# Rotating the first batch's queries and keys in two halves of tokens, with 18 filler matmuls in place of 28

**Trace summary.** How to read it: one execution, slowest core, us unless ns; L and a number is a source line. 1 busy time by engine, 2 the same in 40 slices (tenths; PEclk the granted TensorE clock), 3 DMA queues, 4 the chain that set the end, 5 groups by cost and what they waited for, 6 DMA issues and landing times.

```text
span 1070.3 us, 19748 instructions
## 1 busy us (share of the span) xinstructions
PE 1030.2 (96%) x7205; PEld 570.0 (53%) x7205; DVE 904.9 (85%) x1827; ACT 713.6 (67%) x1040; POOL 502.5 (47%) x756
## 2 busy tenths in 40 slices
PE   8998999999999999999999999999999999999997
PEld 6644445454555545554555545455555545455567
DVE  4977789898998989899898989989898988989167
ACT  3156677676767767776767767776676767676652
POOL 7532113845167533846146551865238361623325
PEclk9999999999999999999999999999999999999999
DMA  4002300031002300032001400023000410000000
GB/s 186 2 22 34 54 2 12 26 77 17 22 22 31 65 3 22 22 69 30 16 8 38 78 2 22 21 43 55 1 22 5 80 16 22 2 8 16 2 20 22
DMA packets 21138, 32.58 MB, mean 30 GB/s; under 512 B 3312, under 2 KB 12656, under 8 KB 20656
## 3 DMA queue, kind: packets, MB, share of 16 engines
q1 hardware_dynamic: 20896, 31.17, 14.0%
q10 hardware_dynamic: 144, 0.13, 0.0%
HBM read 12.29 MB, written 4.19 MB: 15 GB/s over the span
## 4 chain that ended last, share of the span: by engine, by line
PE 77%; ACT 16%; issue 3%; DVE 2%; DMA 1%; POOL 0%; SPq 0%; ACTq 0%; POOLq 0%; DVEq 0%
PE ps_s L643 21%; ACT prob L945 14%; PE ps_o L659 13%; PE ma L763 10%; PE ma L751 7%; PE ma L752 5%; PE ma L753 5%; PE mb L704 3%; PE ma L737 3%; PE ps_m L629 2%; PE mb L719 1%; PE ma L608 1%; PE mb L688 1%; PE mb L675 1%; PE mb L725 1%
## 5 line engine op out<-in xcount | busy, mean ns | idle before, releaser
L1119 DVE TENSOR_REDUCE row_max<-ps_m 128x1 f32<-128x512 f32 x1024 | 661.0, 683 | 99.6 <-PE ps_m L629 96.4
L945 ACT ACTIVATE prob<-ps_s 128x1024 f32<-128x1024 f32 x512 | 525.4, 1026 | 265.4 <-PE ps_s L643 255.5
L643 PE MATMUL ps_s<-q_stack,k_stack 26*128 26x512 f32 x1024 | 265.1, 494 | 27.3 <-ACT prob L945 19.5
L659 PE MATMUL ps_o<-prob,v_aug 128*32 128x512 f32 x2048 | 272.7, 605 | 0.0
L643 PEld LDWEIGHTS ps_s<-q_stack,k_stack 26*128 26x128 f32 x1024 | 103.5, 181 | 305.1 <-ACT prob L945 249.0
L629 PE MATMUL ps_m<-k_stack,q_stack 24*128 24x512 f32 x1024 | 256.8, 494 | 1.0 <-DVE row_max L1119 0.6
L751 PE MATMUL ma<-feat_rest,wgu_sb 128*128 128x256 f32 x472 | 144.8, 307 | 0.0
L752 PE MATMUL ma<-feat_high,wgu_sb 128*128 128x256 f32 x472 | 132.4, 281 | 0.0
L753 PE MATMUL ma<-feat_high,wgu_sb 128*128 128x256 f32 x472 | 132.1, 280 | 0.0
L763 PE MATMUL ma<-wd_sb,hid 128*128 128x256 f32 x448 | 115.4, 395 | 0.0
L751 PEld LDWEIGHTS ma<-feat_rest,wgu_sb 128*128 128x128 f32 x472 | 88.7, 188 | 29.3 <-DVE hid L1163 19.8
(11 more groups left out here) (200 smaller groups left out, 1231.4 us busy)
## 6 DMA issues: line engine op xcount, KB each, us to landing
q_stack<-feat_hi SPq DMA_DIRECT2D x112, 64.0 KB
xT_sb<-in_xT SPq DMA_DIRECT2D x8, 512.0 KB, 3.7
xr<-in_x SPq DMA_DIRECT2D x16, 256.0 KB, 2.9
out<-xr SPq DMA_DIRECT2D x15, 256.0 KB, 2.2
q_stack<-feat_lo SPq DMA_DIRECT2D x56, 64.0 KB
k_stack<-feat_hi SPq DMA_DIRECT2D x56, 32.0 KB
prob<-in_wg SPq DMA_DIRECT2D x1, 1024.0 KB, 7.3
prob<-in_wu SPq DMA_DIRECT2D x1, 1024.0 KB, 9.3
```

Of the source, the lines that this page charges most:

```text
L643: mm = nc.tensor.matmul(ps_s[:, n % 2, :], k_stack[b.parity][rows, g // GROUPS, kt * P:(kt + 1) * P], q_stack[b.parity][rows, place:place ...
L659: mm = nc.tensor.matmul(ps_o[32 * at:32 * at + 32, :], v_aug[b.parity][:, kt, g, :], prob[:, (4 * quad + i) % 8, :], start=(quad % 8 == 0) ...
L945: nc.scalar.activation(prob[:, at:at + 2, :], ps_s[:, :, :], ACT.Exp, scale=SCALE).then_inc(exp_done, 1)
L1119: nc.vector.tensor_reduce(row_max[:, q % 2, qt % 2, g, place % 4:place % 4 + 1], ps_m[:, max_bank(b, n), :], AX.X, ALU.max).then_inc(maxed, 1)
```

**Starting point.**

| | before |
|---|---|
| median of 3 runs | 1070.07 us (1070.05 to 1070.69) |
| profiled execution, its own time | 1072.1 us |
| profiled execution, span | 1070.3 us |
| PE busy | 1030.2 us (96%) |
| DVE busy | 904.9 us (85%) |
| ACT busy | 713.6 us (67%) |
| POOL busy | 502.5 us (47%) |
| DVE's rotation of Q0 | 14.14 to 17.54 us of the span |
| POOL's rotation of K0 | 14.12 to 16.99 us |
| POOL's rotation of Q1 | 17.62 to 21.32 us |
| first row maximum on DVE starts | 23.29 us |
| first exponential on ACT starts | 56.93 us |

**Reference program.**

```python
q = (x @ Wq.T).reshape(B, S, N_HEADS, HEAD_DIM).transpose(0, 2, 1, 3)      # B = 8, S = 512, 32 heads of 8
k = (x @ Wk.T).reshape(B, S, N_KV_HEADS, HEAD_DIM).transpose(0, 2, 1, 3)   # 8 heads of 8
...
q = q * cos + _rotate_half(q) * sin
k = k * cos + _rotate_half(k) * sin
...
scores = jnp.einsum('bhqd,bhkd->bhqk', q, k) * scale
attn = jax.nn.softmax(scores, axis=-1)
out = jnp.einsum('bhqk,bhkd->bhqd', attn, v)
...
x = _layernorm(x + attention(x))
x = _layernorm(x + ffn(x))
```

**Modification.** The rotation takes a slice of token tiles. VectorE rotates Q0, and GpSimd K0, in two halves: tiles 0 and 1 once two tiles are copied, tiles 2 and 3 once all four are. That is eight operations of half the size on each of the two engines, where there were four. Q1 stays in one piece, behind the whole of Q0. The counts that TensorE waits for follow. The fillers between the projections and the transposes are 18, not 28.

```diff
-FILL_START, FILL_QKV, FILL_FEATURES, FILL_WAIT, FILL_MAX, FILL_KEY = 20, 28, 6, 4, 5, 6
+FILL_START, FILL_QKV, FILL_FEATURES, FILL_WAIT, FILL_MAX, FILL_KEY = 20, 18, 6, 4, 5, 6
...
-        def rotate(eng, ops, chunk, done, n):
+        def rotate(eng, ops, chunk, done, n, toks=slice(0, TT)):
             off, w = ROPE_CHUNKS[chunk]
-            q = qk[:, :, off:off + w].rearrange("p t (d h) -> p t d h", d=HD)
+            q = qk[:, toks, off:off + w].rearrange("p t (d h) -> p t d h", d=HD)
             heads = w // HD
-            s = rot_s[chunk // 2][:, :, 0:w].rearrange("p t (d h) -> p t d h", d=HD)
-            c_ = cos_sb[:].unsqueeze(3).broadcast_to([P, TT, HD, heads])
-            s_ = sin_sb[:].unsqueeze(3).broadcast_to([P, TT, HD, heads])
+            s = rot_s[chunk // 2][:, toks, 0:w].rearrange("p t (d h) -> p t d h", d=HD)
+            tiles = toks.stop - toks.start
+            c_ = cos_sb[:, toks].unsqueeze(3).broadcast_to([P, tiles, HD, heads])
+            s_ = sin_sb[:, toks].unsqueeze(3).broadcast_to([P, tiles, HD, heads])
...
                     if b.first == 0 and u == Q0:
-                        pe.wait_ge(first_q_step, 3)
+                        pe.wait_ge(first_q_step, 6)
                     elif b.first == 0:
-                        pe.wait_ge(first_k_step, 3 if u == K0 else 6)
+                        pe.wait_ge(first_k_step, 6 if u == K0 else 9)
...
-                    dve.wait_ge(mb_read, mb_count(step, "qkv3"))
-                    rotate(dve, nc.vector, 0, first_q_step, 0)
+                    for half in range(2):
+                        dve.wait_ge(mb_read, 2 * half + 2)
+                        rotate(dve, nc.vector, 0, first_q_step, 3 * half, slice(2 * half, 2 * half + 2))
...
-                    pool.wait_ge(mb_read, mb_count(step, "qkv3"))
-                    rotate(pool, nc.gpsimd, 2, first_k_step, 0)
-                    pool.wait_ge(first_q_step, 3)
-                    rotate(pool, nc.gpsimd, 1, first_k_step, 3)
+                    for half in range(2):
+                        pool.wait_ge(mb_read, 2 * half + 2)
+                        rotate(pool, nc.gpsimd, 2, first_k_step, 3 * half, slice(2 * half, 2 * half + 2))
+                    pool.wait_ge(first_q_step, 6)
+                    rotate(pool, nc.gpsimd, 1, first_k_step, 6)
```

**Forecast.** The prediction took the serial chain of fourth copy, Q0 rotation and transposes to bound the pipeline's fill. Ending the rotation 1.25 us earlier gave 1070.07 - 1.25 = 1068.8 us, range 1067.8 to 1070.1 us.

**Outcome.** The kernel needs nearly the same time, 0.22% less.

| | before | after |
|---|---|---|
| median | 1070.32 us (22 runs, lowest 1070.00) | 1068.38 us (22 runs, lowest 1067.86) |
| ratio of after to before | | 0.9978, 95% interval 0.9968 to 0.9988 |
| profiled execution, its own time | 1072.1 us | 1068.61 us |
| profiled execution, span | 1070.3 us | 1066.8 us |
| PE / DVE / ACT / POOL busy | 1030.2 / 904.9 / 713.6 / 502.5 us | 1028.8 / 905.2 / 713.6 / 502.3 us |

The change makes the kernel 1.94 us faster by the medians. Medians are over all executions, while the ratio of the kernel with whole rotations and 18 fillers leaves out its four slowest of 12. The argument there rests on the timelines, and the medians are given beside them.

What follows compares the result with a forecast made beforehand.

Steps and rivals of the forecast that it cites:

- What bounds the stretch: Pipeline fill: fourth tile's copy, VectorE's Q0 rotation and transposes run serially; the 1.25 us shift arrives whole at the end.
- the keys' rotation on GpSimd: Pipeline fill: K0's rotation shrinks like Q0's on VectorE and stays the earlier of the two.
- The fillers: Ahead of the transposes: 18 end between 15.4 and 15.8 us, costing none; 28 would cost about half a microsecond.
- The length of the second half: VectorE's Q0 rotation behind the fourth copy: starts at 14.14 us, ends near 16.3 instead of 17.54, 1.25 us less.
- The line: VectorE's rotation operations: 0.67 us at 256 elements and 1.00 at 512 give about 0.50 us at 128.
- The way to the other side: Behind the hole: fewer fillers, lower clock, some 4 us of TensorE work up to twice as long for half; 1070.8 us.
- The sum: Whole kernel: 1070.07 us less 1.25 us gives 1068.8 us, a gain of 0.12%.
- The chance of 0.08 for faster: Whole kernel: faster by over 0.2% had chance 0.08, within 0.2% 0.89, slower by over 0.2% 0.03.

**Why the prediction held, and why its gain was too small.**

**The main cause.** The kernel gains because half of the first batch's rotation is done ahead of the fourth copy, in time when VectorE and GpSimd were idle, and because the fillers no longer outlast what is left. The rotation of Q0 ended 3.50 us behind the fourth copy before and 1.64 us after, and the median fell from 1070.32 to 1068.38 us. With both halves held back until the fourth copy, and all else as in the change, the rotation ended 3.95 us behind it and the kernel took 1071.77 us beside 1070.58 for the kernel before. Part of that loss is a fallen clock, but the four executions in which it stayed up took 1070.69 to 1071.22 us, still no gain. So the early start is the gain, and splitting alone costs 0.46 us of VectorE's time (3.86 us for two halves, 3.40 for the whole).

**What bounds the stretch: right, but for one engine.** The prediction said that a serial chain of copy, rotation and transposes sets the end there, and that a shift would arrive whole at the end. 1.86 us at the transposes became 1.88 at the first row maximum, 1.90 at the first exponential and 1.94 in the medians. It also said that the keys' rotation on GpSimd would stay the earlier of the two. It did not: it ended 0.55 us ahead of VectorE's rotation before the change and 0.31 us behind it after. That miss cost nothing, as the keys' transposes come 0.46 us behind those of the queries in both kernels.

**The fillers: right in kind, near in size by luck.** The prediction put the end of 18 fillers at 2.4 to 2.8 us behind their start; they took 2.60. It said that 28 would hold back about half a microsecond. With halves and 28 fillers the transposes started 0.71 us later than with 18, with no idle time before them, and the kernel took 1069.46 us beside 1070.58 before. But the half microsecond was reckoned from the end of the rotation (16.81 less 16.3 us), while the transposes start 0.26 us behind that end anyway, and the end came 0.6 us earlier than forecast. The first error made the figure too large and the second too small.

**The length of the second half: the step that failed.** The prediction read 0.50 us for an operation over 128 elements off a line, took 0.45 and 0.65 us for operations over 128 and 256 in its sum, and so about 2.16 us for a half (14.14 to 16.3) and 1.25 us of gain. The half behind the fourth copy took 1.60 us (0.29, 0.39, 0.42 and 0.52), and 1.86 us were gained. The line that it drew through 0.67 us at 256 elements and 1.00 at 512 has a fixed part of 0.34 us. But both numbers were measured while GpSimd rotated K0 beside VectorE. With GpSimd idle the operations took 0.29 us at 128 elements, 0.42 at 256 and 0.69 at 512, and the whole rotation 2.21 us in place of 3.40. The fixed part is about 0.15 us (0.69 less twice the 0.27 between 256 and 512). The line thus priced the half as if GpSimd's operations beside it stayed as large as before, but the change halved those too. With K0 left whole and only Q0 in halves, VectorE's second half took 2.02 us, near the prediction's 2.16, and the kernel 1069.39 us beside 1070.58. So 0.42 of the 0.56 us by which the half was priced too high went with GpSimd's smaller operations.

The Trainium skill, VectorE: DVE Perf Modes, in its section on the TRN2 errata, gives (N + 151) / 0.96 ns for an fp32 two-tensor addition, where N is the number of elements per partition. By that page's formula N of 128, 256 and 512 take an estimated 0.29, 0.42 and 0.69 us, and the traces agree for products and sums alike wherever GpSimd was idle (0.29, 0.42, 0.69). The Trainium skill, GPSIMD Engine Reference, section Specifications, says that GpSimd shares its SBUF interfaces with VectorE and contends with its instructions of two SBUF inputs. The traces agree: all four operations read two such tensors, and they took 3.40 us together beside GpSimd and 2.21 without.

**The way to the other side: a real danger, met elsewhere.** The prediction feared that fewer fillers would let TensorE's clock fall behind the hole. After the change TensorE is idle for 0.33 us ahead of the transposes and the granted clock reads 1.00 throughout. With whole rotations and 18 fillers it was idle for 2.17 us, and the clock read 0.50 from 17 to 20 us, which put off the first row maximum by 0.62 us. With halves and no filler it was idle for 2.46 us, and in the profiled execution the clock stayed low from about 15.4 to 52.9 us; the executions took 1068.31 to 1083.38 us. The price also was more than the 2 us that the prediction gave it: with whole rotations and 18 fillers five of 12 executions took 1085.7 to 1095.1 us, though no trace shows what happened in these five. So the two parts of the change need each other: 18 fillers are enough only for the shorter hole, and 28 are too many for it.

**The sum.** 1068.8 us was forecast, 1068.38 measured, inside the range of 1067.8 to 1070.1. That they lie so close is in part luck: the sum started from a median of three executions, 1070.07 us, and 22 executions gave 1070.32. From there it would have given 1069.07, 0.69 us too slow. The difference of the medians, 1.94 us, is 0.18%; the ratio's interval, 0.12% to 0.32%, lies on both sides of the 0.2% that parted "within" from "faster", and the ratio itself, 0.22%, is past it. The chance of 0.08 for faster was low, for the reason above.

What stays open: halves of the same shape took 1.60 us behind the copies in the kernel after, but 1.80 us in the run with both halves late, where GpSimd's operations fell at other moments beside them. No run told apart how this hangs on the moments. Open too is why the clock fell in executions without a long hole: three of 35 executions of the kernel before took about 1080 us at a mean clock of 0.987, and none of them has a trace.

**What to carry to other kernels.**

Where a stage waits for the last of several tiles, let idle engines work on the tiles that are there: splitting cost 0.46 us here and the early half won 2.3 (3.95 less 1.64 us). Before a duration is scaled from a trace, look at what the neighbour engine did beside it, and take one that was measured alone, or count on the neighbour shrinking too. When a hole gets shorter, its fillers must get fewer with it, and not before.

**What the runs showed of the hardware.**

- Two-input fp32 operations of VectorE took 1.4 to 1.5 times as long beside GpSimd's rotation of whole K0: 3.40 us for 2.21 (whole), 2.02 for 1.41 (half). Beside GpSimd's halves, of half as many elements, a half took 1.60 to 1.95 us. The product over 256 elements took 0.67 us for 0.43, and the sum over 512 1.11 for 0.69.
- A clock that has fallen can stay low for long, though TensorE's records are dense. In the kernel with halves and no fillers TensorE was busy for all of the 4 us from 44 to 48 at 0.50, and the level rose only at about 52.9 us; in the profiled execution with whole rotations and 18 fillers it was back by 21 us. Executions with a hole of 2.2 to 2.5 us took between nothing and 25 us more than the rest. The longest, at 1095 us, have no trace; from their mean clock of 0.970 they were at the lower level for some 66 us, an estimate (0.030 x 1093 us of span / 0.5).
- The last small load landed 3.84 us behind its issue in one profiled execution and 5.41 in another, and shifted all that follows by 1.57 us. Compare spans from an event behind the loads.
